# A recommendation model with feature crosses: one gathered column of thirteen tiles fetched row by row from SyncE and ScalarE instead of one column of seven tiles from SyncE

**Profile.** One profiled execution on the slowest core, in us unless ns is written; L12 is line 12 of the kernel. 1 busy time (PEld: TensorE's weight loads), 2 busy tenths in 40 slices (PEclk: granted clock), 3 DMA queues, 4 the chain that ended last, 5 costly groups with the idle time before them and its releaser, 6 DMA issues.

```text
span 544.6 us, 8600 instructions
## 1 busy us (share of the span) xinstructions
PE 442.5 (81%) x2326; PEld 236.0 (43%) x2326; DVE 143.4 (26%) x228; ACT 159.4 (29%) x265; POOL 390.9 (72%) x413
## 2 busy tenths in 40 slices
PE   3758978686896969899596988979697899959988
PEld 0124544252533435354253534435353444526777
DVE  3003323131241322314032131323232132311412
ACT  1303333222231231324133232323333232332332
POOL 5777777777777777777777777777777777777710
PEclk9999999799898989989798998979999899987998
DMA  8633323233332323323233332324333232332300
GB/s 265 139 58 26 29 25 30 28 28 26 28 27 27 30 25 28 28 28 26 28 28 28 27 28 28 28 29 28 27 28 27 29 26 28 27 27 25 27 10 1
DMA packets 18757, 19.56 MB, mean 36 GB/s; under 512 B 9040, under 2 KB 10067, under 8 KB 18697
## 3 DMA queue, kind: packets, MB, share of 16 engines
q0 software_dynamic: 13088, 13.43, 30.1%
q1 hardware_dynamic: 5200, 5.25, 3.1%
q10 hardware_dynamic: 422, 0.35, 0.2%
HBM read 18.99 MB, written 0.01 MB: 35 GB/s over the span
## 4 chain that ended last, share of the span: by engine, by line
POOL 52%; PE 21%; issue 17%; DMA 8%; SPq 1%; ACT 1%; DVE 1%; POOLq 0%; DVEq 0%
POOL emb L234 52%; PE l_ps L622 7%; DMA w1p_sb<-ow_pairs_dram 5%; PE gram_ps L601 4%; PE tr_ps L650 3%; DMA emb<-table_dram,rows 2%; PE l_ps L690 1%; PE tr_ps L574 1%; PE gram_ps L690 1%; PE l_ps L628 1%; PE gram_ps L669 0%; PE l_ps L615 0%; SPq L199 0%; ACT feat L406 0%; PE gram_ps L697 0%
## 5 line engine op out<-in xcount | busy, mean ns | idle before, releaser
L234 POOL DMA_INDIRECT emb<-table_dram,rows x409 | 390.7, 955 | 128.5 <-issue 123.2
L622 PE MATMUL l_ps<-w_sb,feat 128*128 128x512 f32 x390 | 203.5, 672 | 6.4 <-ACT feat L406 3.6
L622 PEld LDWEIGHTS l_ps<-w_sb,feat 128*128 128x128 f32 x390 | 80.5, 216 | 111.0 <-issue 88.8
L574 PE MATMUL tr_ps<-ident_sb,emb 128*128 128x128 f32 x208 | 37.2, 301 | 54.2 <-DMA emb<-table_dram,rows 53.1
L308 DVE COPY gram_c<-gram_ps 32x432 f32<-32x432 f32 x60 | 36.5, 609 | 142.4 <-PE gram_ps L601 142.0
L413 ACT COPY slots<-feat 64x512 f32<-64x512 f32 (+3 forms) x66 | 58.6, 888 | 34.8 <-DVE feat L277 32.8
L601 PEld LDWEIGHTS gram_ps<-slots 64*128 64x128 f32 x960 | 56.1, 188 | 26.8 <-issue 15.5
L425 ACT COPY gram_c<-gram_ps 32x432 f32<-32x432 f32 x60 | 30.5, 509 | 125.6 <-PE gram_ps L601 125.3
L601 PE MATMUL gram_ps<-slots 64*128 64x108 f32 x960 | 61.2, 277 | 6.7 <-DVE gram_c L308 6.7
L277 DVE COPY feat<-tr_ps 128x512 f32<-128x512 f32 (+1 forms) x32 | 15.7, 492 | 177.5 <-PE tr_ps L574 177.5
L574 PEld LDWEIGHTS tr_ps<-ident_sb,emb 128*128 128x128 f32 x208 | 25.9, 151 | 80.1 <-issue 78.6
(11 more groups left out here) (70 smaller groups left out, 177.1 us busy)
## 6 DMA issues: line engine op xcount, KB each, us to landing
emb<-table_dram SPq DMA_DIRECT2D x896, 0.2 KB
emb<-table_dram,rows POOLq DMA_INDIRECT x409, 3.3
w_sb<-ow_dram SPq DMA_DIRECT2D x3, 1024.0 KB, 9.6
w1p_sb<-ow_pairs_dram SPq DMA_DIRECT2D x1, 708.0 KB
w_sb<-ow_dram SPq DMA_DIRECT2D x1, 512.0 KB, 21.7
w_sb<-ow_dram SPq DMA_DIRECT2D x1, 256.0 KB, 12.6
idx_raw<-idx_dram ACTq DMA_DIRECT2D x1, 208.0 KB, 2.6
w1d_sb<-ow_dram SPq DMA_DIRECT2D x1, 128.0 KB
```

Of the source, the lines that this page charges most:

```text
L234: pool.indirect_dma_start(out=emb[:, t % RING, c // 2, c % 2 * D:(c % 2 + 1) * D], out_offset=None, in_=table, in_offset=bass.IndirectOffs ...
L574: last = nc.tensor.transpose(tr_ps[:, n % 2, (k - a) * P:(k - a + 1) * P], emb[:, t % RING, k, :], ident_sb[:])
L622: nc.tensor.matmul(l1_ps[t % 2][:], feat[t % 2][:, n - 1, :], w1_sb[:, n - 1, :], start=False, stop=False)
```

**Old kernel.**

| what | before |
|---|---|
| median of three runs (lowest to highest) | 546.03 us (545.71 to 546.96) |
| the profiled execution, its span | 546.9 us, 544.6 us |
| TensorE matmul busy | 442.5 us (81%) |
| VectorE busy | 143.4 us (26%) |
| ScalarE busy | 159.4 us (29%) |
| GpSimd busy | 390.9 us (72%) |
| the chain that ended last, by engine | GpSimd 52%, TensorE 21%, issue 17%, DMA 8% |
| TensorE's transposes waiting for gathers | 53.1 us in 23 waits |
| SyncE: the first 64 one-row transfers issued | in 29.16 us |
| SyncE: all 896 one-row transfers issued, waits included | in 431.70 us |

**Task.**

```python
B, NF, D, V, NDENSE = (2048, 26, 64, 12500, 13)
h = relu(dense @ dw1 + db1)
dense_emb = relu(h @ dw2 + db2)                          # B x 64
sparse_emb = emb_tables[arange(NF)[None, :], sparse_idx] # B x 26 x 64
emb = concatenate([dense_emb[:, None, :], sparse_emb], axis=1)
inter = einsum('bfd,bgd->bfg', emb, emb)
pairs = inter[:, iu0, iu1]                               # the 351 pairs above the diagonal
z = concatenate([emb.reshape(B, -1), pairs], axis=1)
z = relu(z @ ow1 + ob1)                                  # 512
z = relu(z @ ow2 + ob2)                                  # 256
z = relu(z @ ow3 + ob3)                                  # 128
return z @ ow4 + ob4
```

**Change tried.**

- The last column of thirteen tiles, instead of seven, is fetched by one-row transfers: nine tiles from SyncE (`SP_TILES`) and four from ScalarE (`ACT_TILES`). ScalarE issues 40 in tile 0, and from tile 1 on 12, 16 and 12 at three places of a tile, until its 512 rows are issued. They land in a buffer of their own (`row_pair`) and no longer wait for the ring.
- The row numbers are multiplied by the bytes of a row on VectorE, and the transfers address the table as bytes.
- The copies into `slots` read the transposed features from PSUM, group by group, both halves by the engine that evacuates the group, instead of from the evacuated copy (VectorE's function is ScalarE's, shown, with VectorE's copy).
- Stages of the upper layers move: those of batch 3 ahead to tile 14, those of batch 4 into tile 15, with other PSUM banks. The last tile has five groups instead of four, and its Gram stands ahead of the first layer's last two feature pairs.
- The weights of layers 2 to 4 are loaded from ScalarE's queue. TensorE's program gets an alignment at its start.

```diff
-ROW_TILES = [2, 4, 6, 8, 10, 12, 15]
-ROWS_AT_ONCE = 32
+SP_TILES = [2, 4, 5, 7, 9, 11, 12, 14, 15]
+ACT_TILES = [3, 6, 10, 13]
+ROW_TILES = SP_TILES + ACT_TILES
+SP_ROWS = 32
+ACT_FIRST = 40
+ACT_ROWS = (12, 16, 12,)
 BATCHES = [(0, 4), (4, 8), (8, 12), (12, 14), (14, 15), (15, 16)]
...
-SLOT_PARTS = [(0, 8), (8, 13)]
-LAST_PARTS = [(0, 8), (8, 12), (12, 13)]
+LAST_GROUPS = [(0, 4), (4, 8), (8, 10), (10, 12), (12, 13)]
...
+        row_pair = sb("row_pair", [P, len(ROW_TILES), 2 * D])
...
+        table_bytes = table.bitcast(U8).rearrange("(o v) d -> o (v d)", o=1)
...
-            return {12: (2, 0), 13: (2, 2), 14: (3, 0)}.get(t)
-
-        def mid_stage(t):
-
-            return {13: (2, 1), 14: (2, 3)}.get(t)
+            return {12: (2, 0), 13: (2, 2), 14: (3, 2)}.get(t)
+
+        def mid_stages(t):
+
+            return {13: [(2, 1)], 14: [(2, 3), (3, 0), (3, 1)]}.get(t, [])
...
+        def upper_ps(b, s):
+
+            if b == 3 and s < 2:
+                return gram_ps[:, 2 + s, :]
+            if b == 4:
+                return l1_ps[0][:] if s == 1 else gram_ps[:, 3, :]
+            return tr_ps[:, 1, :]
...
-            sp.dma_start(w2_sb[:], ow2.rearrange("(k p) n -> p k n", p=P)).then_inc(w234_in, 16)
-            sp.dma_start(w3_sb[:], ow3.rearrange("(k p) n -> p k n", p=P)).then_inc(w234_in, 16)
-            sp.dma_start(w4_sb[:], ow4).then_inc(w234_in, 16)
-
-            sp.wait_ge(row_step, 3)
-            for i, t in enumerate(ROW_TILES):
-                if t >= RING:
-                    sp.wait_ge(transposed, (t - RING + 1) * NG)
-                for p in range(0, P, ROWS_AT_ONCE):
-                    _, r = nc.values_load_multi_w_load_instructions(
-                        row_of[0:1, i, p:p + ROWS_AT_ONCE], engines=[mybir.EngineType.SP], min_val=0,
-                        max_val=NF * V - 1, skip_runtime_bounds_check_because="DVE clamps every row number")
-                    for k in range(ROWS_AT_ONCE):
-                        sp.dma_start(emb[p + k:p + k + 1, t % RING, NP - 1, D:2 * D],
-                                     table[bass.ds(r[k], 1), :]).then_inc(row_gathered[i], 16)
+
+            sp.wait_ge(row_step, 4)
+            for i in range(len(SP_TILES)):
+                for p in range(0, P, SP_ROWS):
+                    r = row_numbers(mybir.EngineType.SP, i * P + p, SP_ROWS)
+                    for k in range(SP_ROWS):
+                        sp.dma_start(row_pair[p + k:p + k + 1, i, D:2 * D].bitcast(U8),
+                                     table_bytes[:, bass.ds(r[k], ROW_BYTES)]).then_inc(row_gathered[i], 16)
...
-            nc.vector.tensor_scalar(row_of[:], row_f[:], float(V - 1), float((NF - 1) * V),
+            nc.vector.tensor_scalar(row_n[:], row_f[:], float(V - 1), float((NF - 1) * V),
                                     ALU.min, ALU.add).then_inc(row_step, 1)
+            dve.wait_ge(row_step, 3)
+            nc.vector.tensor_single_scalar(row_of[:], row_n[:], float(ROW_BYTES), ALU.mult).then_inc(row_step, 1)
...
-            def even_slots(t, a, b):
-                act.wait_ge(feat_act, 2 * t + (1 if b <= 8 else 2))
-                act.wait_ge(feat_dve, 2 * t + (1 if b <= 12 else 2))
...
+            def group_slots(t, n):
+                a, b = groups(t)[n]
+                for half, base in ((0, a), (1, NP + a)):
+                    src = tr_ps[half * D:(half + 1) * D, n % 2, 0:(b - a) * P].rearrange(
+                        "p (k c h j) -> p h j c k", k=b - a, h=2, j=HALF)
+                    for h in range(2):
+                        last = nc.scalar.copy(slots[t % 2][h * D:(h + 1) * D, :, :, base:base + b - a], src[:, h])
                 last.then_inc(slots_act, 1)
...
+
+            def fetch_rows(t, part):
+
+                first = ACT_FIRST + (t - 1) * sum(ACT_ROWS) + sum(ACT_ROWS[:part]) if t else 0
+                end = min(first + (ACT_ROWS[part] if t else ACT_FIRST), P * len(ACT_TILES))
+                while first < end:
+                    i, p = divmod(first, P)
+                    n = min(end - first, P - p, 32)
+                    r = row_numbers(mybir.EngineType.Activation, (len(SP_TILES) + i) * P + p, n)
+                    for k in range(n):
+                        act.dma_start(row_pair[p + k:p + k + 1, len(SP_TILES) + i, D:2 * D].bitcast(U8),
+                                      table_bytes[:, bass.ds(r[k], ROW_BYTES)]).then_inc(
+                                          row_gathered[len(SP_TILES) + i], 16)
+                    first += n
...
                 evac_features(t, 0)
+                group_slots(t, 0)
                 if t >= 1:
                     pick_pairs(t - 1)
+                    fetch_rows(t, 0)
                     hidden1(t - 1)
                 dense_slots(t)
-                even_slots(t, *SLOT_PARTS[0])
-                if mid_stage(t):
-                    upper_act(*mid_stage(t))
+                if t == 0:
+                    act.dma_start(w2_sb[:], ow2.rearrange("(k p) n -> p k n", p=P)).then_inc(w234_in, 16)
+                    act.dma_start(w3_sb[:], ow3.rearrange("(k p) n -> p k n", p=P)).then_inc(w234_in, 16)
+                    act.dma_start(w4_sb[:], ow4).then_inc(w234_in, 16)
+                if t == 0:
+                    act.wait_ge(row_step, 4)
+                fetch_rows(t, 1)
+                for stage in mid_stages(t):
+                    upper_act(*stage)
                 evac_features(t, 2)
-                even_slots(t, *SLOT_PARTS[1])
+                group_slots(t, 2)
+                if t >= 1:
+                    fetch_rows(t, 2)
...
+            pe.addr_align(256, offset=34)
...
                 if 2 * t + n // 2 > 0:
-                    pe.wait_ge((feat_act, feat_dve)[n % 2], 2 * t + n // 2)
+                    pe.wait_ge((slots_act, slots_dve)[n % 2], 2 * t + n // 2)
...
+            def last_transposes(n):
+                a, b = LAST_GROUPS[n]
+                if n in (2, 3):
+                    pe.wait_ge(last_gathered[n - 2], 32 * (b - a))
+                else:
+                    pe.wait_ge(gathered[LAST % RING][3], (LAST // RING + 1) * 32 - 16 * len(
+                        [u for u in ROW_TILES if u % RING == LAST % RING]))
+                    pe.wait_ge(row_gathered[ROW_TILES.index(LAST)], 16 * P)
+                for k in range(a, b):
+                    home = row_pair[:, ROW_TILES.index(LAST), :] if n == 4 else emb[:, LAST % RING, k, :]
+                    last = nc.tensor.transpose(tr_ps[:, n % 2, (k - a) * P:(k - a + 1) * P], home, ident_sb[:])
+                last.then_inc(transposed, 1)
...
-                if mid_stage(t):
-                    upper(*mid_stage(t), 2 * t + 1)
+                for stage in mid_stages(t):
+                    upper(*stage, 2 * t + 1)
...
             gram(14, 1)
-            upper(3, 1, 30)
+            upper(3, 3, 30)
             transposes(15, 0)
             last_features1(0, 5)
             turn_pairs(14, 31)
             pairs1(14)
-            pe.wait_ge(upper_out, 14)
+            pe.wait_ge(upper_out, 16)
             transposes(15, 1)
             turn_hidden1(14)
             last_features1(5, 9)
-            upper(3, 2, 31)
-            transposes(15, 2)
-            upper(3, 3, 31)
+            upper(4, 0, 31)
+            upper(4, 1, 31)
+            pe.wait_ge(pairs_in, 15)
+            last_transposes(2)
             last_features1(9, 11)
-            pe.wait_ge(upper_out, 16)
-            transposes(15, 3)
-            last_features1(11, 13)
+            pe.wait_ge(dense_slot, LAST + 1)
+            pe.wait_ge(slots_act, 2 * LAST + 2)
+            last_transposes(3)
+            upper(4, 2, 31)
+            last_transposes(4)
+            upper(4, 3, 31)
+            last_features1(11, 12)
             last_gram()
-            last_features1(13, 14)
-            upper(4, 0, 32)
+            last_features1(12, 14)
             turn_pairs(15, 32)
-            upper(4, 1, 32)
             last_pairs1()
-            upper(4, 2, 32)
             last_layer2()
-            upper(4, 3, 32)
             last_layer3()
             last_layer4()
```

More of the change, by code:

```diff
@@ L10 @@
 U32 = mybir.dt.uint32
+U8 = mybir.dt.uint8
 ALU = mybir.AluOpType
@@ L47, in bass_dlrm_kernel @@
     TILES = B // P
+    ROW_BYTES = 4 * D
     NF = idx.shape[2]
@@ L85, in bass_dlrm_kernel @@
         rows = sb("rows", [P, TILES, NF], U32)
[L86 to L89, removed]
+        row_raw = sb("row_raw", [len(ROW_TILES), P], I32)
+        row_wrap = sb("row_wrap", [len(ROW_TILES), P])
+        row_f = sb("row_f", [len(ROW_TILES), P])
+        row_n = sb("row_n", [len(ROW_TILES), P])
+        row_of = sb("row_of", [len(ROW_TILES), P], I32)
+        row_pair = sb("row_pair", [P, len(ROW_TILES), 2 * D])
         emb = sb("emb", [P, RING, NP, 2 * D])
@@ L129, in bass_dlrm_kernel @@
         row_step = sem("row_step")
+        last_gathered = [sem(f"last_gathered{i}") for i in range(2)]
         out_stored = sem("out_stored")
```

(145 more changed lines are left out.)

19 lines of the change are left out of this document (9 added, 10 removed).

**Effect.** The edit saved 2.2% of the run time.

| what | before | after |
|---|---|---|
| median (lowest to highest) | 545.66 us (544.58 to 546.96, 10 runs) | 533.87 us (531.06 to 536.64, 9 runs) |
| ratio to before, 95% interval | | 0.9779 [0.9754, 0.9805] |
| the profiled execution, its span | 546.9, 544.6 us | 532.7, 530.9 us |
| TensorE waiting for gathers | 53.1 us, 23 waits | 20.4 us, 9 waits |
| TensorE's features waiting for ScalarE's copies | 3.6 us, 7 waits | 20.0 us, 11 waits |

The median time fell by 11.8 us. By the interval of the ratio the kernel is 2.0 to 2.5% faster. The two profiled executions lie 14.2 us apart, so what follows from their traces explains 13.7 us of span and not the 11.8 us of the medians exactly.

What follows compares the result with a forecast made beforehand. The prediction took GpSimd's gathers to bound the kernel, with TensorE the chain in the tail. From 546.0 us it took 7.5 for six fewer gathers and 3.5 for the tail, giving 535.0 us, between 530 and 541.

Steps and rivals of the forecast that it cites:

- Six fewer gathers, 7.5 us: GpSimd, tiles 3 to 14: 403 gathers instead of 409, at 1.25 us each on the path, take away 7.5 us.
- The end, 3.5 us, because the last gathers' landing becomes the bound: Tail behind tile 14's last gather: TensorE stages of 3.8 us move ahead; 3.5 us counted, as the last gathers' landing then bounds.
- The one-row transfers in time: SyncE's 1,152 single-row transfers: about 0.38 us each without the register operation, against 0.42 us available in about 485 us.
- The way to the other side that was named: SyncE: rows still at 0.456 us need 525 us, tile 15's last land at 545, time about 565 us; slower given 0.13.
- ScalarE within TensorE's slack: ScalarE's 40 transfers a tile, about 15 us: features and hidden layers perhaps 1 us late, within TensorE's 3 us slack a tile.

**Why the prediction held, and which of its terms were mis-sized.**

**The main cause.** The kernel became 11.8 us faster, 545.7 to 533.9, because GpSimd's gathers, the bound up to tile 12, reach TensorE earlier, and because TensorE then no longer waits for gathers in tiles 13 and 14. In the traces, of a span 13.7 us shorter, tile 12's third group of transposes came 7.8 us earlier (423.55 to 415.77 us), and from there to the end it took 115.1 us instead of 121.1. With the columns of seven tiles instead of thirteen fetched by rows, and all else as changed, the kernel took 539.3 us: the columns are worth about 5.4 us in the median. With one gather left out in each of tiles 7 to 12, which is 7.5 us of GpSimd's time, the kernel took 526.1 us; with as many left out behind tile 12, two in each of tiles 13 to 15, 533.9, as the changed kernel: a gather saved early counts in full, one saved behind tile 12 not at all. The other 6.4 us are not taken apart in full: with batch 3's stages put back the median rose by 2.5 us, within the spread, and no run gave VectorE back the copies of before as they were.

**The total.** The forecast was 535.0 us between 530 and 541, and 533.87 was measured. It was made up of 7.5 us for six gathers fewer and 3.5 us for the end of the kernel. That it came so near is in part luck: less of the six gathers counted than was forecast, and shorter gathers and a higher clock, which were not in the sum, made up for it.

**Six fewer gathers, 7.5 us.** The count and the 1.25 us a gather were right, the claim that all six lie on the path was not. Four of the six lie ahead of tile 12's third group, 5.0 us. By then the gathers were also shorter by 3.4 us and had begun 0.4 us earlier, and the transposes began 0.9 us later behind their last gather, for a reason that is not shown; together that is about the 7.8 us. The shorter gathers are a thing the prediction passed over: 944 ns in the mean instead of 955, or 4.6 us over all 403. The lengthened ones of before ran beside VectorE's copies from SBUF to SBUF (28 of the 30 above 955 ns, up to 1.33 us); in the changed kernel these copies read PSUM. With VectorE's copies reading SBUF again, the time above 944 ns went from 0.3 to 1.8 us, so the cause is shown, though not the whole size: the copies of before had another shape. The Trainium skill's page "SBUF — State Buffer", section "Who interferes with whom", says that a VectorE copy in a two-port mode and a GpSimd operation lock each other out of a shared pair of SBUF ports. The trace agrees as far as it goes: nearly all lengthened gathers ran beside copies from SBUF, and beside copies from PSUM the mean was 944 ns. In which mode a copy ran no run here shows, and 24 gathers of before ran beside such copies and took 955 ns or less.

**The end, 3.5 us, because the last gathers' landing becomes the bound.** The size was near: from the start of tile 14's last transposes to the end it is 51.4 us instead of 54.1, 2.8 less. The reason was wrong. With the last gather 7.5 us earlier the kernel took the same 533.9 us, so TensorE's own chain and not the landing is the bound there. Moving the two second-layer stages ahead of tile 14's gathers filled what would have been left of TensorE's waits of 4.24 and 1.40 us. It also kept its clock: the first layer's ten matmuls on tile 14's last features took 4.56 us at a granted clock of 1.00 (2.4 GHz) instead of 6.98 in a stretch granted 0.63. With batch 3's stages put back, a wait of 3.07 us and a clock of 0.66 came back with them; the median rose by 2.5 us, within the spread, and the traced span by 4.0. Together 3.8 us of stages and 2.4 us of clock went; about 3.2 us came back as idle time of TensorE behind tile 14 (5.8 us before, 9.0 after). Among the waits that are new are the last Gram's for copies that VectorE makes alone, 0.45 us, and one for the last pairs, which no late stage fills any more, 0.65; others are waits of 0.3 to 0.6 us for copies and activations. No run tried them one by one.

**The one-row transfers in time.** The forecast was 0.38 us a row on SyncE, with 0.42 as the limit; 0.401 was measured, and the last row was issued 36 us before its tile's last transposes. The way to the other side that was named was real: addressed by row number, as before, a row cost 0.491 us on SyncE and the kernel took 603.6 us. That price was put too low, at 565 us with 0.456 us a row, since it was taken from the first 64 rows of before. Those hold one load of 32 row numbers (a step of 2.55 us between two rows, where it is 408 ns elsewhere), and every 32 rows need one. All 896 rows of before took 431.70 us, 0.482 each, and in the trace no step is longer than these loads, so no wait for the ring is in it: at 0.482 the same sum would have given about 595 us, by estimate. The 0.38 rests on the same 64 rows.

**ScalarE within TensorE's slack.** The forecast was a delay of about 1 us a tile against 3 us of slack. ScalarE's 40 rows of tile 0 took 14.61 us and kept TensorE waiting 7.6 us for a feature copy, where it was 0.62 with no rows fetched by ScalarE; later waits reach 2.1 us a tile, 20.0 us in all instead of 3.6. The time was not lost, since nearly all of it lies ahead of where TensorE follows the gathers: it was 15.6 us behind the gathers in tile 1 and caught up by about 4.4 us a tile, to 2.5 us in tile 4, and at tile 12 it waited 4.43 us for gathers. The estimate of 1 us a tile was low, the conclusion right.

**What to carry to other kernels.**

When a producer and a consumer run close together, ask up to which tile the consumer still waits: work taken from the producer ahead of that point counted in full here (7.75 us in the medians for 7.5), behind it not at all. A small register operation ahead of each of a thousand small transfers is worth removing by computing the offsets once in a vector operation (0.491 to 0.401 us a row here). The price of a small transfer is to be taken over many of them, with the loads of their addresses (0.482 us a row over all 896 of before, 0.456 over the first 64). Independent matmuls put into a wait of TensorE can pay twice, for their own time (3.8 us here) and for the clock that would have fallen (2.4 us).

**What the runs showed of the hardware.**

- A single register operation of 37 ns in front of a transfer cost 90 ns a transfer on SyncE (0.491 against 0.401 us over 1,152 transfers). A load of 32 row numbers into registers made the step between two transfers about 2.5 us instead of 0.32 or 0.41.
- VectorE copies from SBUF to SBUF lengthened GpSimd's gathers beside them, 28 of 52, from 0.94 up to 1.33 us; with the copies reading PSUM one gather in 403 took over 0.955 us.
- Behind waits of 4.24 and 1.40 us TensorE's granted clock was 0.63 in the ten matmuls of tile 14 before, and 0.66 behind one of 3.07 us with the stages put back; the ten took 2.4 us longer at 0.63 than at 1.00. In tile 12, behind waits of 4.18 us before and 4.43 us after, it was 0.74 and 0.80 over the same ten matmuls, so a longer wait did not go with a lower clock in every tile.
